# Keys as 128 packed rows, and own orders of work for the start and the drain

**Profile.** One profiled execution on the slowest core, in us unless ns is written; L12 is line 12 of the kernel. 1 busy time (PEld: TensorE's weight loads), 2 busy tenths in 40 slices (PEclk: granted clock), 3 DMA queues, 4 the chain that ended last, 5 costly groups with the idle time before them and its releaser, 6 DMA issues.

```text
span 1574.9 us, 34593 instructions
## 1 busy us (share of the span) xinstructions
PE 1493.0 (95%) x10144; PEld 1012.1 (64%) x10299; DVE 1377.8 (87%) x4496; ACT 1319.7 (84%) x4431; POOL 959.2 (61%) x1400
## 2 busy tenths in 40 slices
PE   4678999999999999999999999999999999999997
PEld 2455666666666666666666666666666666666654
DVE  3776899999999999999999999999999999999886
ACT  3666888889888889988888998888899888889876
POOL 3222666676666667666666766666676666666567
PEclk9667999999999999999999999999999999999999
DMA  4520000000000000000000000000000000000000
GB/s 114 139 71 18 16 20 16 9 20 20 20 17 20 16 9 20 20 20 16 20 18 10 17 20 20 16 20 18 11 16 20 20 16 20 20 11 8 10 3 4
DMA packets 87140, 36.09 MB, mean 23 GB/s; under 512 B 29672, under 2 KB 86952, under 8 KB 86952
## 3 DMA queue, kind: packets, MB, share of 16 engines
q1 hardware_dynamic: 70312, 25.48, 7.2%
q10 hardware_dynamic: 16640, 8.39, 1.9%
HBM read 19.16 MB, written 2.10 MB: 13 GB/s over the span
## 4 chain that ended last, share of the span: by engine, by line
PE 69%; ACT 14%; DVE 9%; POOL 4%; issue 3%; DMA 1%; SPq 1%; POOLq 0%; ACTq 0%; another core or an unknown queue 0%; DVEq 0%
PE psC L291 43%; PE psA L291 13%; PE psB L291 7%; ACT PTB L768 5%; ACT PTA L768 5%; DVE nmA L1217 2%; ACT TE L768 2%; DVE TE L1478 2%; POOL accO L1766 1%; DVE PTB L1342 1%; DVE nmB L1349 1%; PE psB L540 1%; POOL TE L1754 1%; ACT yh L768 1%; PE psC L616 1%
## 5 line engine op out<-in xcount | busy, mean ns | idle before, releaser
L1766 POOL TENSOR_TENSOR accO<-accO,TE 128x512 f32<-128x512 f32 x192 | 246.6, 1285 | 138.9 <-DVE TE L1478 131.2
L1478 DVE SCALAR_TENSOR_TENSOR TE<-psC,gate,TE 128x128 f32<-128x128 f32 x1024 | 287.1, 343 | 33.8 <-PE psC L291 18.9
L768 ACT ACTIVATE TE<-psC,gate 128x128 f32<-128x128 f32 x1024 | 303.7, 422 | 12.9 <-PE psC L291 11.5
L1478 DVE SCALAR_TENSOR_TENSOR TE<-psC,gateO,TE 128x128 f32<-128x128 f32 x1024 | 284.8, 344 | 25.1 <-PE psC L291 22.6
L768 ACT ACTIVATE TE<-psC,gateO 128x128 f32<-128x128 f32 x1024 | 288.0, 378 | 15.4 <-PE psC L291 10.7
L291 PE MATMUL psC<-Vh,xTh 128*128 128x512 f32 x512 | 269.3, 526 | 2.9 <-DVE TE L1478 1.2
L291 PE MATMUL psC<-Oh,ch 128*128 128x512 f32 x512 | 264.2, 516 | 0.2
L1754 POOL TENSOR_TENSOR TE<-TE 128x256 f32<-128x256 f32 x256 | 190.2, 743 | 68.9 <-DVE TE L1478 67.7
L291 PE MATMUL psC<-Vh,xTl 128*128 128x512 f32 x512 | 202.6, 396 | 0.0
L291 PE MATMUL psC<-Oh,cl 128*128 128x512 f32 x512 | 201.7, 394 | 0.0
L291 PE MATMUL psC<-Ol,cb 128*128 128x512 bf16 x451 | 176.0, 390 | 0.0
(11 more groups left out here) (229 smaller groups left out, 3767.3 us busy)
## 6 DMA issues: line engine op xcount, KB each, us to landing
bdB<-Ks SPq DMA_DIRECT2D x128, 64.0 KB, 2.0
bdA<-QKb SPq DMA_DIRECT2D x128, 32.0 KB, 1.9
raw<-in_L_ffn_v_w ACTq DMA_DIRECT2D x8, 512.0 KB, 4.3
raw<-in_L_ffn_o_w ACTq DMA_DIRECT2D x8, 512.0 KB, 4.1
x_sb<-in_x SPq DMA_DIRECT2D x32, 64.0 KB, 2.0
ctx_sb<-in_ctx SPq DMA_DIRECT2D x32, 64.0 KB, 2.0
mrow_i<-in_mask_BxS_if SPq DMA_DIRECT2D x32, 64.0 KB, 3.2
bias_sb<-in_mask_Bx1xSxS_ff SPq DMA_DIRECT2D x32, 64.0 KB, 2.1
```

What stands on the lines that cost most here:

```text
L768: return A.activation(o, i, func, **kw)
L1478: m = V.scalar_tensor_tensor(TE[:, i, e], psC[:, p, e * P:(e + 1) * P], gates[:, e:e + 1], TE[:, i, e], ALU.mult, ALU.add)
L1766: G.tensor_tensor(accO[:], TE[:, slot(b, H1)] if h == 1 else accO[:], TE[:, slot(b, H1 + h)], ALU.add).then_inc(o_fe, 1)
```

**Starting point.**

| what | us |
|---|---|
| median of three runs | 1576.2 |
| the profiled execution: its own time | 1576.64 |
| its span | 1574.9 |
| TensorE busy | 1493.0 (95%) |
| VectorE busy | 1377.8 (87%) |
| ScalarE busy | 1319.7 (84%) |
| GpSimd busy | 959.2 (61%) |
| TensorE busy in the last 50 + 75 us | 47.41 + 64.01 |
| mean granted clock of TensorE | 0.974 of full |

**Reference program.**

```python
x = x + L0_xattn(layernorm(x), ctx, mask, Wq, bq, Wk, bk, Wv, bv, Wo, bo)   # 16 heads of 8, causal
x = x + L0_ffn(layernorm(x), Ws1, Ws2, W1, W2, Wr)
x = x + L1_xattn(layernorm(x), ctx, bias, wq, wk, wv, wo)                   # 16 heads of 8
x = x + L1_ffn(layernorm(x), q_w, k_w, v_w, o_w, sel_v_w, sel_o_w, rscale)  # 8 heads of 128

# in both cross attentions:
q = x @ Wq (+ bq);  k = ctx @ Wk (+ bk);  v = ctx @ Wv (+ bv)   # each [128, 16, 8]
p = softmax(q . k * scale + mask or bias);  out = (p . v) @ Wo
# in L1_ffn, for each head h of 8, with gates from a top 2 of 8:
v[h] = sum over e of gate_v[h, e] * (x @ v_w[h, e])
out += sum over e of gate_o[h, e] * (ctx[h] @ o_w[h, e])
```

**Change tried.** The keys of both attentions are made by one matmul each, with compact weights (`WkC0`, `WkC1`) whose 128 columns are the 16 heads in the order slot, row of the head, group. DMAs spread these rows into the block-diagonal operands: four of them for `bdA`, twelve for `bdB` (four slots times three parts). The ones that the row maximum of the first attention is multiplied with are written into `bdA` once. The key's bias is a column and is added to 128 elements a partition. Every engine's order is new: a `start` and an `end` are written out step by step, and the period between them, run for i from 7 to B - 1, has the steps in another order and with other offsets.

```diff
-    MROW0 = HD
+    MROW0, ROW0 = 0, 2
-        WkS0 = sb("WkS0", [P, NH, SLOT], BF16)
+        WkC0 = sb("WkC0", [P, P], BF16)
-        WkS1 = sb("WkS1", [P, NH, SLOT])
+        WkC1 = sb("WkC1", [P, P])
-        Ks1 = sb("Ks1", [P, NT, P], F32R)
+        Kc0 = sb("Kc0", [P, P], BF16)
+        Kc1 = sb("Kc1", [P, 2, P], F32R)
...
+        def compact(tile):
+            return tile[:].rearrange("p (j d t) -> p t j d", j=NJ, d=HD)
+        def heads_in(raw_w):
+            return raw_w.rearrange("p (t j d) -> p t j d", t=NT, j=NJ)
 # TensorE
             def a_keys(b):
-                for t in range(NT):
-                    m = mm(psA[:, 1, t * P:(t + 1) * P], wk0f[:, t * P:(t + 1) * P], ctxTb[:])
-                m.then_inc(a_k, 1)
+                mm(psA[:, 1, 0:P], WkC0[:], ctxTb[:]).then_inc(a_k, 1)
             def b_keys(b):
-                for t in range(NT):
-                    m = mm(psB[:, 1, t * P:(t + 1) * P], wk1f[:, t * P:(t + 1) * P], ctxT[:, b % 2])
-                m.then_inc(b_k, 1)
+                mm(psB[:, 1, 0:P], WkC1[:], ctxT[:, b % 2]).then_inc(b_k, 1)
 # ScalarE
             def a_keys(b):
-                act.wait_ge(a_utr, b)
                 act.wait_ge(s_bdA, 64 * b)
-                copy(flat(Kb), psA[:, 1, :]).then_inc(a_kb, 1)
+                copy(Kc0[:], psA[:, 1, 0:P]).then_inc(a_kb, 1)
             def b_keys(b):
-                act.wait_ge(b_utr, b)
-                copy(Qh1f.bitcast(F32R), psB[:, 1, :]).then_inc(b_kh, 1)
+                act.wait_ge(s_bdB, 16 * NJ * 3 * b)
+                copy(Kc1[:, 0], psB[:, 1, 0:P]).then_inc(b_kh, 1)
             def b_queries(b):
-                act.wait_ge(b_ks, b + 1)
+                act.wait_ge(b_utr, b)
 # VectorE
             def zeros():
+                for j in range(NJ):
+                    m = V.memset(bdA[SLOT * j + MROW0:SLOT * j + MROW0 + 2, :, j, :], 1.0)
             def b_keys(b):
-                V.scalar_tensor_tensor(flat(Ks1[:]), Qh1f, less_k[:], psB[:, 1, :], ALU.mult, ALU.add).then_inc(b_ks, 1)
+                V.tensor_tensor(Kc1[:, 1], psB[:, 1, 0:P], f(Kc1[:, 0]), ALU.subtract).then_inc(b_ks, 1)
 # GpSimd
             def a_keys(b):
-                pool.wait_ge(a_s2, 4 * b)
-                G.tensor_tensor(Kb, Kb, along(bkS[:], P), ALU.add).then_inc(a_ks, 1)
+                G.tensor_tensor(Kc0[:].unsqueeze(1), Kc0[:].unsqueeze(1), along(bkC[:], P), ALU.add).then_inc(a_ks, 1)
 # SyncE
             def a_keys(b):
                 for j in range(NJ):
-                    load(bdA[rows, :, j, :], Kb[rows], s_bdA)
+                    load(bdA[SLOT * j + ROW0:SLOT * j + ROW0 + HD, :, j, :], Kc0[SLOT * j:SLOT * (j + 1)], s_bdA)
             def b_keys(b):
                 for j in range(NJ):
-                    load(f(bdB[rows, :, j, :]), f(Ks1[rows]), s_bdB)
+                    for r in range(3):
+                        load(f(bdB[SLOT * j + HD * r:SLOT * j + HD * (r + 1), :, j, :]),
+                             f(Kc1[SLOT * j:SLOT * (j + 1), r % 2]), s_bdB)
 # every engine
-            for i in range(B + 6):
+            start()
+            for i in range(7, B):
                 period(i)
+            end()
 # the start of TensorE's order, up to the first product of an expert
+            def start():
+                columns()
+                a_ctxt(0); a_keys(0); selectors(); b_keys(0); a_values(0); a_xt(0); a_queries(0); a_scores(0, 0)
+                products()
...
+                b_xt(0); a_xt(1); a_ctxt(1); a_queries(1); a_keys(1); b_queries(0); b_scores(0, 0)
...
+                values(0, 0, 1)
```

More of the change, by code:

```diff
@@ L295, in columns, with warm @@
                 pe.wait_ge(s_const, ONES32)
[L296 to L298 removed]
+                pe.wait_ge(s_rows, 2)
+                mm(psA[:, 0, 1:2], rows3[:, 1].rearrange("a j s -> a (j s)"), ones32[0:1, 0:1])
                 pe.wait_ge(s_bqk, 32)
[L300 to L302 removed]
+                mm(psA[:, 0, 8:8 + NT], bias_rows.rearrange("t j s -> t (j s)"), ident[0:NT, 0:NT]).then_inc(s_colT, 1)
+            def warm(n):
+                pe.wait_ge(s_const, IDENT)
+                for _ in range(n):
+                    mm(heads_of(psC[:, 1, 0:512]), ident_b[:], over_heads(ident_b[:], NJ))
             def selectors():
@@ L1143, in _, with start @@
-            weights0()
-            for i in range(B + 6):
+            def start():
+                weights0()
+                a_ctxt(0)
+                weights1()
+                a_keys(0)
+                a_xt(0)
+                a_queries(0)
+                a_values(0)
+                products()
+                b_keys(0)
+                cut(0)
+                a_exp(0, 0)
+                a_exp(0, 1)
+                a_exp(0, 2)
+                cut(1)
+                a_exp(0, 3)
+                a_values2(0)
+                a_unnorm(0)
+                cut(2)
+                a_att(0)
+                a_proj(0)
+                cut(3)
+                a_x1t(0)
+                cut(4)
+                a_gap(0)
+                a_shared(0, 0)
+                a_shared(0, 1)
+                cut(5)
+                a_ht(0)
+                cut(6)
+                cut(7)
+                b_xt(0)
+                b_values(0)
+                a_ctxt(1)
+                a_xt(1)
+                cut(8)
+                a_keys(1)
+                b_queries(0)
+                a_queries(1)
+                cut(9)
+                a_values(1)
+                a_values2(1)
+                b_exp(0, 0)
+                cut(10)
+                b_exp(0, 1)
+                b_exp(0, 2)
+                b_trans(0, 0)
+                b_trans(0, 1)
+                b_exp(0, 3)
+                cut(11)
+                a_exp(1, 0)
+                a_exp(1, 1)
+                b_trans(0, 2)
+                a_exp(1, 2)
+                a_exp(1, 3)
+                cut(12)
+                b_trans(0, 3)
+                a_unnorm(1)
+                b_unnorm(0)
+                cut(13)
+                a_att(1)
+                a_proj(1)
+                b_att(0)
+                cut(14)
+                a_x1t(1)
+                b_keys(1)
+                a_gap(1)
+                a_shared(1, 0)
+                cut(15)
+                a_shared(1, 1)
+                a_ht(1)
+                c_xt(0)
+                a_ctxt(2)
+                a_xt(2)
+                b_xt(1)
+                a_keys(2)
+                b_queries(1)
+                b_values(1)
+                a_queries(2)
+                a_values(2)
+                b_exp(1, 0)
+                b_exp(1, 1)
+                c_gexp(0)
+                a_values2(2)
+                b_exp(1, 2)
+                b_trans(1, 0)
+                b_exp(1, 3)
+                b_trans(1, 1)
+                c_products(0, 0)
+                b_trans(1, 2)
+                c_products(0, 1)
+                a_exp(2, 0)
+                a_exp(2, 1)
+                a_exp(2, 2)
+                a_exp(2, 3)
+                b_trans(1, 3)
+                a_unnorm(2)
+                b_unnorm(1)
+                a_att(2)
+                a_proj(2)
+                b_att(1)
+                b_keys(2)
+                a_x1t(2)
+                c_exp(0, 0)
+                a_gap(2)
+                c_exp(0, 1)
+                a_shared(2, 0)
+                a_shared(2, 1)
+                a_ht(2)
+                a_ctxt(3)
+                a_keys(3)
+                b_values(2)
+                c_trans(0, 0)
+                b_xt(2)
+                c_trans(0, 1)
+                a_values(3)
+                a_xt(3)
+                b_queries(2)
+                c_xt(1)
+                a_queries(3)
+                a_values2(3)
+                values(0, 0)
+                b_exp(2, 0)
+                c_gexp(1)
+                b_exp(2, 1)
+                b_trans(2, 0)
+                b_exp(2, 2)
+                c_products(1, 0)
+                c_products(1, 1)
+                b_trans(2, 1)
+                b_exp(2, 3)
+                a_exp(3, 0)
+                a_exp(3, 1)
+                values(0, 1)
+                a_exp(3, 2)
+                b_trans(2, 2)
+                a_exp(3, 3)
+                b_trans(2, 3)
+                c_exp(1, 0)
+                a_unnorm(3)
+                b_unnorm(2)
+                c_exp(1, 1)
+                values(0, 2)
+                a_att(3)
+                values(0, 3)
+                a_proj(3)
+                values(0, 4)
+                b_att(2)
+                values(0, 5)
+                values(0, 6)
+                b_keys(3)
+                a_x1t(3)
+                values(0, 7)
+                c_context(0, 0)
+                a_gap(3)
+                c_short(0, 0)
+                a_shared(3, 0)
+                c_context(0, 1)
+                c_short(0, 1)
+                a_shared(3, 1)
+                a_ht(3)
+                outputs(0, 0)
+                b_values(3)
+                outputs(0, 1)
```

(303 more changed lines are left out.)

2236 lines of the change are left out of this document (1845 added, 391 removed).

**After the run.** Change in run time: -2.5%.

The kernel after takes 1535.64 us (median of four runs, 1535.35 to 1535.75) beside 1575.77 us before: a ratio of 0.9745, 95% interval 0.9729 to 0.9762. The profiled execution has a span of 1533.9 us.

What follows compares the result with a forecast made beforehand. TensorE was taken to bound the kernel over most of its length. From 1576.2 us, 27 for the key matmuls, 15 for the start and 4 for the drain were subtracted, giving 1530 us, range 1508 to 1554.

Steps and rivals of the forecast that it cites:

- the key matmuls: Both attentions' key products: each key made once, three quarters of links of 0.89 and 0.22 us gone, about 27 us.
- the start: First 150 us, about 78 us lost to idling and lower clock: an order of its own was estimated to win 15 us.
- the drain: Last 125 us, TensorE busy for 111.4 of them: estimated gain 4 us.
- the new steady order: Steady periods: at best wins the 0.64 us a period in which TensorE is idle; nothing counted.
- the extra transfers: SyncE's queue: eight more DMA issues per batch, 0.60 us each, 4.8 us with room in 45.8 us; nothing counted.
- TensorE bounds the kernel: Over most of the kernel's length TensorE sets the time: busy 887.87 of 900 us in the steady stretch.
- the second chain that I named: In the start: 16 loads and cuts of expert weights stay as a chain, limiting the estimated gain to 15 us.
- the way that I named for a slower kernel: Steady periods: later key landing and new order add a 1 us wait each, start gains nothing; 1581 us; slower 0.03.

**Why the prediction was right, and where its terms were not.**

The forecast was 1530 us, by three terms: 27 us for the key matmuls, 15 us for the start, 4 us for the drain, with nothing counted for the new steady order or for the extra transfers. 1535.64 us were measured. The direction and the size hold, the split does not.

| term | forecast, us | measured, us |
|---|---|---|
| three quarters of the key matmuls | 27 | 25 |
| new steady order, with the lighter passes of the packed keys | 0 | 14 |
| start | 15 | 3 |
| drain | 4 | 0 |

**The main cause.** The key matmuls are worth 25 us of the 40, and the new orders have to be there for that. With the key matmuls issued four times again in the kernel after, it took 1560.56 us, 24.9 us more, and its period grew by 0.83 us, which is what three quarters of a link of 0.89 us and one of 0.22 us in the chain of before come to. TensorE was busy all but 1.52 us of 900 there, so its sum of work is the period. The other 14 us (1574.64 us for the kernel before, run beside it, against those 1560.56) come mostly from the steady stretch: the period with the same matmuls is 45.24 us in place of 45.81, and over 24 periods that is 13.7 us.

**"TensorE bounds the kernel" was nearly true, and not enough.** It was busy 98.7% of the steady stretch by its trace, and 99.1% in a trace with all its records of a kernel as fast. Still, with only the first of each four key matmuls issued in the kernel before, from the second batch on, the gain was 17.5 us and not 25 (1556.69 beside 1574.14 us). So something else stands close under TensorE's period in the old order. In three kernels of the old order with light key matmuls the period is 45.19 to 45.48 us, where TensorE's own sum allows under 45. In one of them, with packed keys, TensorE is idle 0.86 us a period, about half of it in a wait for GpSimd's values, which doesn't show in the kernel before. The chains of these kernels run through VectorE's maxima and sums and GpSimd's sums and values. Which step of them binds isn't shown, and moving the loads of the masks, on which GpSimd waited some 1.2 us a period, gained nothing (1566.68 beside 1565.22 us). The new order doesn't have this limit: TensorE is idle 0.08 us a period with the key matmuls issued four times and 0.17 us with one.

**The new steady order: 0.64 us a period named as the most that it could win, and counted as nothing.** It won most of that, some 14 us in all. With the old keys and the new orders the period is 45.46 us, 0.35 us less than before, or 8.3 us over 24 periods. The packed keys' shorter passes on the other engines, with their other transfers, bring another 0.22 us a period, 5.4 us, with TensorE's work unchanged. The 0.64 us were themselves read too high, since matmul records are missing in the trace of before: a kernel with one step of SyncE's order moved, as slow as the one before (1575.65 us), has all of them, and TensorE idle 0.40 us a period. From there it fell to 0.08 us. That is 0.32 of the 0.57 us a period; for the other 0.25 us TensorE is busy for less time with the same matmuls, and why stays open, as the ends of matmuls are modelled in the profile.

**The start: 15 us forecast, some 3 us measured.** This is the term that failed most. The first result came 4.9 us sooner, but with the key matmuls issued four times again it came 2.7 us sooner, and only those are the order's. I took low clock and idle time for room that a new order can use. It mostly can't: in the first 150 us TensorE's busy time went from 99.24 to 94.22 us, so that it is idle for longer, with granted clocks of 0.83, 0.60 and 0.85 in the three stretches of 50 us, where they were 0.82, 0.67 and 0.73. The clock of the middle stretch isn't the order's alone: two kernels with the same orders had 0.68 and 0.73 there. The loads of the second chain that I named, the sixteen loads and cuts of expert weights, aren't the limit: with each load an eighth of its size the kernel took 1536.42 us, and the first result came 1.6 us sooner in its fastest execution. The cuts themselves, the dependent steps of the first batches and the low clock are left; no run tells them apart.

**The drain: 4 us forecast, nothing measured.** From batch 24 to the last result the kernel after takes 2.5 us less than the one before. With the key matmuls issued four times again it takes 272.4 us, beside 272.2 us before, and with the key matmuls cut in the old order it takes 269.7 us, as in the kernel after. So those 2.5 us are the key matmuls, and the drain's own order won nothing.

**The extra transfers: free, but only by the new order.** I counted nothing for eight more issues a batch, since several experts' groups stand between making and use. With the packed keys put alone into the old order the kernel took 1630.55 us, 56 us more than before, with TensorE waiting 27.6 and 15.0 us in 900 us for the two operands. I had asked whether SyncE has room (it has, though twelve issues took 8.5 us and not twelve times 0.60) and not when its issues can begin. In the old order VectorE's pass over the second key started 9.0 us after ScalarE's copy, and with 9.2 us of issues behind it those of the first attention's keys came too late. Moving that one pass up took the time to 1565.22 us. In the kernel after the pass starts 2.9 us after the copy does, and not 9.0 us. So the way that I named for a slower kernel, a wait of 1 us a period from the later landing of the keys, was real and larger than I had it (2.3 us a period), and the change avoided it by its order. The page "DMA: Bandwidth & Descriptors" of the Trainium skill, in "Rules for kernel authors", advises to issue a transfer early, compute, and wait for it late; the run with the moved line agrees, with 65 us for an earlier start of the issues.

The start and the drain were counted some 16 us too high and the steady order 14 us too low, and these nearly cancel. The total came out right by more luck than its range shows.

**What to carry to other kernels.**

When the busiest engine is at 98% or 99%, a second chain may stand close below it, and work taken from the busy engine pays only until that one is reached. The share of the chain of waits outside the engine is a hint at most: it was 31% before, and 34% and 17% in two kernels with the orders and keys of the kernel after and nearly the same period. The kernel with that work simply left out tells more (17.5 us in the old order, against 24.9 us for putting it back into the new one). Before idle time is read off a trace, compare the counts of matmuls and weight loads, as missing records look like idle time (0.64 us a period here, where 0.40 is right). When one transfer becomes three, look in the queue's order for what releases the first and what stands behind the last, as the mean use of the queue says nothing about it. A new layout and a new order can be a loss and a small gain apart (+56 and -10 us here) and a gain of 40 us together, so try them together before one is dropped.

**What the runs showed of the hardware.**

The issues of the narrow transfers are no shorter than those of the wide ones. In the kernel before an issue that moved 64 KB, and one that moved 32 KB, from 32 partitions to 32, took 601 ns of SyncE in the median. In the kernel after those that moved 16 KB and 8 KB, from 32 partitions to 8, took 672 ns, and one began each 0.71 us. So in either form half the data takes the same time, and time on the queue goes with the number of transfers here. Four times less data in each gives nothing back.
